# Cond block and Mamba block on 8 cores: another prologue (k and wo products in plain fp32, weight casts on ScalarE, softmax sums by the exponential, new loads)

**Trace summary.** One profiled execution on the slowest core, in us unless ns is written; L12 is line 12 of the kernel. 1 busy time (PEld: TensorE's weight loads), 2 busy tenths in 40 slices (PEclk: granted clock), 3 DMA queues, 4 the chain that ended last, 5 costly groups with the idle time before them and its releaser, 6 DMA issues.

```text
span 400.1 us, 2777 instructions; the slowest of 8 cores (391.3 to 400.1 us)
## 1 busy us (share of the span) xinstructions
PE 306.4 (77%) x880; PEld 161.1 (40%) x880; DVE 355.1 (89%) x349; ACT 163.1 (41%) x240; POOL 239.7 (60%) x136
## 2 busy tenths in 40 slices
PE   6689379575699997576986668978867969667786
PEld 5457268564577742122322223324323324222242
DVE  5788987879949949989999999999999999999942
ACT  1223033363034346524584536476466345233200
POOL 3661994529300002676787897888878967877710
PEclk9698959988969999987999999999998999998999
DMA  7999999970000009980000000000000000000002
GB/s 175 256 308 225 344 323 303 286 220 0 2 1 1 0 8 174 296 265 0 0 0 0 2 1 0 0 0 1 0 0 2 0 0 0 0 0 1 2 0 105
DMA packets 12126, 33.00 MB, mean 82 GB/s; under 512 B 1776, under 2 KB 1904, under 8 KB 12112
## 3 DMA queue, kind: packets, MB, share of 16 engines
q1 hardware_dynamic: 12112, 32.83, 28.5%
HBM read 31.71 MB, written 1.11 MB: 82 GB/s over the span
## 4 chain that ended last, share of the span: by engine, by line
DVE 39%; issue 22%; PE 20%; DMA 8%; ACT 4%; POOL 4%; SPq 3%; DVEq 0%; ACTq 0%; POOLq 0%
DVE arena L855 15%; DVE arena L811 13%; PE bankA L288 6%; DMA arena<-bc_d 5%; PE bankA L280 3%; DVE arena L633 3%; DMA arena<-in_wk 3%; SPq L257 2%; ACT bankA L589 2%; POOL wq_lo L899 2%; PE bankA L450 2%; PE bankB L387 2%; PE bankB L450 2%; DVE sT_lo L646 2%; POOL wk_lo L899 1%
## 5 line engine op out<-in xcount | busy, mean ns | idle before, releaser
L948 POOL TENSOR_TENSOR arena<-arena 128x1024 f32<-128x1024 f32 x63 | 150.9, 2395 | 93.8 <-DVE arena L855 90.5
L462 PE MATMUL bankB<-arena,ident 128*128 128x512 f32 x252 | 127.5, 643 | 56.8 <-POOL arena L948 47.9
L855 DVE TENSOR_TENSOR_SCAN arena<-bankA,arena 128x1024 f32<-128x1024 f32 x64 | 145.7, 2278 | 0.1
L589 ACT ACTIVATE bankA<-arena,neg_a 128x511 f32<-128x511 f32 x128 | 83.1, 681 | 108.0 <-DVE arena L855 107.7
L462 PEld LDWEIGHTS bankB<-arena,ident 128*128 128x128 f32 x252 | 46.7, 199 | 136.3 <-POOL arena L948 79.7
L811 DVE TENSOR_TENSOR arena<-bankB,arena 128x1024 f32<-128x1024 f32 x64 | 77.1, 1204 | 2.3 <-DMA arena<-bc_d 2.0
L633 DVE SCALAR_TENSOR_TENSOR arena<-arena 128x1024 f32<-128x1024 f32 x16 | 29.1, 1851 | 1.9 <-issue 1.9
L398 PE MATMUL bankB<-arena,w_inz 128*128 128x512 f32 x64 | 29.3, 600 | 0.9 <-ACT arena L546 0.9
L771 DVE SCALAR_TENSOR_TENSOR arena<-bankA,cols,arena 128x511 f32<-128x511 f32 (+2 forms) x24 | 17.9, 748 | 4.3 <-ACT arena L537 3.7
L888 POOL TENSOR_TENSOR rstd<-mv,minus_half 128x1 f32<-128x1 f32 x12 | 8.0, 666 | 19.8 <-DVE mv L622 19.8
L398 PEld LDWEIGHTS bankB<-arena,w_inz 128*128 128x128 f32 x64 | 12.3, 194 | 17.5 <-issue 15.9
(11 more groups left out here) (150 smaller groups left out, 457.1 us busy)
## 6 DMA issues: line engine op xcount, KB each, us to landing
arena<-bc_d SPq DMA_DIRECT2D x14, 512.0 KB, 14.7
arena<-in_w_emb SPq DMA_DIRECT2D x4, 1024.0 KB, 22.9
arena<-in_w_ada SPq DMA_DIRECT2D x4, 1024.0 KB, 26.2
w_inx<-in_w_inx SPq DMA_DIRECT2D x1, 2048.0 KB, 25.5
arena<-in_w_gate SPq DMA_DIRECT2D x1, 2048.0 KB, 25.6
w_inz<-in_w_inz SPq DMA_DIRECT2D x1, 2048.0 KB, 13.3
arena<-in_w_out SPq DMA_DIRECT2D x1, 2048.0 KB, 13.0
arena<-in_x SPq DMA_DIRECT2D x4, 256.0 KB, 4.3
```

The source lines that it names most:

```text
L462: mm = pe.matmul(ybank, ident[:, :], work[u % WR][:, n, :], start=(k == 0 and n == 0), stop=(u in (LAST - 1, c * UN + UN - 1) and n == NU ...
L589: e = act.activation(dA[u % len(dA)][:, n, 1:T], dt[:, c % DTS, 1:T], ACT.Exp, scale=neg_a[:, s:s + 1])
L855: dve.tensor_tensor_scan(w, dA[u % len(dA)].rearrange("p n t -> p (n t)"), w, 0.0, ALU.mult, ALU.add).then_inc(S["scanned"], 1)
L948: pool.tensor_tensor(work[u % WR], work[u % WR], c_bc[:, NU * k:NU * (k + 1), :], ALU.mult).then_inc(S["hc_done"], 1)
```

**Starting point.**

| | us |
|---|---|
| median of 3 runs (400.68 to 402.61) | 402.42 |
| the profiled execution: time, span of its slowest core | 401.88, 400.1 |
| spans of the 8 cores | 391.3 to 400.1 |
| busy in the span: PE, DVE, ACT, POOL | 306.4, 355.1, 163.1, 239.7 |

**Computes.**

```python
# b = 8 sequences, T = 512, D = 512, DI = 1024, N = 16 states, R = 64
def layer0(x, emb, src_mask, ...):
    xn = _ln(x, ln_w, ln_b)
    q = xn @ Wq + bq
    k = xn @ Wk + bk + (1.0 - src_mask) * -1000000.0
    q = softmax(q.reshape(b, t, h, dh), axis=-1)
    k = softmax(k.reshape(b, t, h, dh), axis=1)
    v = ((xn @ Wv + bv) * src_mask).reshape(b, t, h, dh)
    att = einsum('bnhd,bnhl->bhdl', k, v)
    y = einsum('bnhd,bhdl->bnhl', q, att).reshape(b, t, d)
    scale, shift = split((silu(emb) @ W_emb + b_emb)[:, None, :], 2, axis=2)
    hh = silu(_ln(y, ln2_w, ln2_b) * (1.0 + scale) + shift) @ W_out + b_out
    return x + hh
def layer1(x, c, ...):
    shift, scale, gate = split(silu(c) @ ada_w.T + ada_b, 3)
    xn = _layernorm(x, ln_g, ln_b) * (1.0 + scale) + shift
    x_in, z = split(xn @ in_proj_w.T, 2)
    u = silu(causal depthwise conv of x_in, 4 taps)
    dt_r, B, C = split(u @ x_proj_w.T, [R, R + N])
    dt = softplus(dt_r @ dt_proj_w.T + dt_proj_b)
    h = h * exp(dt * A) + dt * u * B            # step by step over T
    y = (sum over N of h * C + u * D_param) * silu(z)
    return x + gate * (y @ out_proj_w.T)
```

**Change tried.** k and wo are used as plain fp32 with one product each. ScalarE casts `wq_hi` and `wv_hi`. All rows that are spread over partitions (cond, mask, three biases) arrive as one row and are spread by TensorE and copied out by ScalarE. The q exponential is made by head with the maximum as its bias and gives the sum. Weights are laid out in memory so that a partition's part is contiguous. The order of loads, of the embedding and ada products, and of GpSimd's work is another.

```diff
# SyncE: loads
-            by_rows = lambda a, k: a.rearrange("(k p) n -> p k n", k=k)
+            by_rows = lambda a, k: a.rearrange("p (k n) -> p k n", k=k)
...
-            sp_.dma_start(maskrow, on_all(d["mask"])).then_inc(S["mask_in"], 16)
             sp_.dma_start(wq, by_rows(d["wq"], DT)).then_inc(S["wq_in"], 16)
-            sp_.dma_start(cond_bc, d["cond_row"].to_broadcast([P, C])).then_inc(S["cond_in"], 16)
+            sp_.dma_start(wv, by_rows(d["wv"], DT)).then_inc(S["wv_in"], 16)
...
+            sp_.wait_ge(S["v_mm"], TT)
             sp_.dma_start(w_gate, by_rows(d["w_gate"], DT)).then_inc(S["wgate_in"], 16)
-            sp_.wait_ge(S["v_mm"], TT)
-            sp_.dma_start(w_inz, by_rows(d["w_inz"], DT)).then_inc(S["winz_in"], 16)
...
# which embedding (emb) and ada products stand where on VectorE
-        ADA_BEHIND_V, ADA_BEHIND_Y = [[], [0], [1, 2], [3, 4, 5]], [6, 7]
+        EMB_BEFORE_K = 4
+        ADA_BEHIND_V, ADA_BEHIND_Y = [[], [0], [1], [2]], [3, 4, 5, 6, 7]
# TensorE
+            pe.wait_ge(S["rows_in"], 16)
+            for r in range(4):
+                pe.matmul(bankB[:, r, :], ident[0:1, 0:1].to_broadcast([1, P]), rows[:, r * D:(r + 1) * D], start=True, stop=True).then_inc(S["rows_mm"], 1)
...
-            pe.wait_ge(S["wk_hi"], 1)
+            pe.wait_ge(S["wk_in"], 16)
+            pe.wait_ge(S["rows_sb"], 6)
             for k in range(DT):
-                pe.wait_ge(S["xnT_hi"], k + 1)
+                pe.wait_ge(S["xnT_sb"], k + 1)
                 for m in range(DT):
-                    high(bankB[:, m, :], block_of(wk_hi, m), rows_of(xnT_hi), k)
-            pe.wait_ge(S["wk_lo"], DT)
-            for m in range(DT):
-                low(bankB[:, m, :], (block_of(wk_lo, m), rows_of(xnT_hi)), (block_of(wk_hi, m), rows_of(xnT_lo)), DT,
-                    S["xnT_lo"] if m == 0 else None).then_inc(S["kT_mm"], 1)
+                    mm = pe.matmul(bankB[:, m, :], wk[:, k, m * P:(m + 1) * P], xnT[:, k, :], start=(k == 0), stop=(k == DT - 1))
...
# wo: the products of hi and lo parts go (as for k), and
+            pe.wait_ge(S["wo_in"], 16)
+            for t in range(TT):
+                for k in range(DT):
+                    if t == 0:
+                        pe.wait_ge(S["sT_done"], k + 1)
+                    mm = pe.matmul(bankA[:, t, :], sT[:, k, t * P:(t + 1) * P], wo[:, k, :], start=(k == 0), stop=(k == DT - 1))
+                mm.then_inc(S["wo_mm"], 1)
# ScalarE
+            for r, (out, function) in enumerate(((cond_bc[:, 0:D], ACT.Silu), (cond_bc[:, D:2 * D], ACT.Silu), (maskrow, ACT.Identity),
+                                                 (bq_bc, ACT.Identity), (bv_bc, ACT.Identity), (bo_bc, ACT.Identity))):
+                act.wait_ge(S["rows_mm"], r + 1)
+                act.activation(out, bankB[:, r % 4, :], function).then_inc(S["rows_sb"], 1)
...
+            for name, hi, w in (("wq", wq_hi, wq), ("wv", wv_hi, wv)):
+                act.wait_ge(S[name + "_in"], 16)
+                act.activation(hi, w, ACT.Identity).then_inc(S[name + "_hi"], 1)
...
             for t in range(TT):
-                act.wait_ge(S["q_shift"], t + 1)
-                act.activation(q_sb[:, t, :], q_sb[:, t, :], ACT.Exp).then_inc(S["q_exp"], 1)
+                act.wait_ge(S["q_max"], t + 1)
+                for h in range(HEADS):
+                    q = q_sb[:, t, h * DH:(h + 1) * DH]
+                    act.activation(q, q, ACT.Exp, bias=nqmax[:, t, h:h + 1], accum_out=qsum[:, t, h:h + 1]).then_inc(S["q_exp"], 1)
...
-            act.activation(wo_hi, wo, ACT.Identity).then_inc(S["wo_hi"], 1)
# VectorE
-            high_weights("wk", wk_hi, wk)
             two_parts(xnT_hi, xnT_lo, xnT, S["xnT_sb"], S["xnT_hi"], S["xnT_lo"])
-            high_weights("wq", wq_hi, wq)
...
-            high_weights("wv", wv_hi, wv)
...
-                matvec(embv, w_emb, 3 + t, emb_in, S["emb_done"])
+                matvec(embv, w_emb, EMB_BEFORE_K + t, emb_in, S["emb_done"])
...
-            two_parts(sT_hi, sT_lo, sT, S["sT_done"], S["sT_hi"], S["sT_lo"])
# GpSimd: wk_lo, wo_lo and the q shift go, x + b_out moves behind q's normalisation, and
-            low_weights("winx", winx_lo, w_inx, winx_hi)
-            for t in range(TT):
+            for t in range(TT):
+                pool.wait_ge(S["winx_hi"], t + 1)
+                pool.tensor_tensor(winx_lo[:, t, :], w_inx[:, t, :], winx_hi[:, t, :], ALU.subtract).then_inc(S["winx_lo"], 1)
                 inverse_root(2, t)
```

More of the change, by code:

```diff
@@ L26, in build @@
     PAIRS = HEADS // 2
-    KC = d["cond_row"].shape[1] // P
-    C = KC * P
-    DI = d["w_out"].shape[0]
+    C = d["rows"].shape[1] - 4 * D
+    DI = d["w_dt"].shape[1]
     CT = DI // P
@@ L106, in build @@
         bq_bc, bv_bc, bo_bc, maskrow = (place(n, D) for n in ("bq", "bv", "bo", "mask"))
+        rows = place("q", C + 4 * D)[0:1, :]
         gate_bc = place("gate", D)
@@ L114, in build @@
         W2 = CT * (D + XP) + DI
-        assert W2 + max(WD, 2 * NU * T) <= 2 * DT * C
-        wk_hi, wq_hi = tiled(part("wk_hi", WD, "w_inx"), DT), tiled(part("wq_hi", WD, "w_inx", WD), DT)
+        assert W2 + 2 * NU * T <= 2 * DT * C
+        wq_hi = tiled(part("wq_hi", WD, "w_inx"), DT)
         wv_hi, xnT_hi = tiled(part("wv_hi", WD, "w_inz"), DT), tiled(part("xnT_hi", TD, "w_inz", WD), DT)
-        wo_hi, sT_hi = tiled(part("wo_hi", WD, "w_emb", W2), DT), tiled(part("sT_hi", TD, "xn"), DT)
         winx_hi, xmT_hi = tiled(part("winx_hi", DT * DI, "wk"), DT), tiled(part("xmT_hi", TD, "wv"), DT)
-        wk_lo, wq_lo, wv_lo, wo_lo = (tiled(part(n + "_lo", WD, n), DT) for n in ("wk", "wq", "wv", "wo"))
+        wq_lo, wv_lo = (tiled(part(n + "_lo", WD, n), DT) for n in ("wq", "wv"))
         winx_lo, xmT_lo = tiled(part("winx_lo", DT * DI, "w_inx"), DT), tiled(part("xmT_lo", TD, "wo"), DT)
-        xnT_lo, sT_lo = tiled(part("xnT_lo", TD, "xnT"), DT), tiled(part("sT_lo", TD, "ekT"), DT)
+        xnT_lo = tiled(part("xnT_lo", TD, "w_gate"), DT)
         b_bc, c_bc = tiled(place("w_ada", N * T), N), tiled(place("wk", N * T), N)
@@ L253, in _ @@
             sp_.wait_ge(S["ada_done"], 2 * DT)
-            rows = d["bc_d"].rearrange("n t -> (n t)").rearrange("(a m) -> a m", a=1)
+            bc_rows = d["bc_d"].rearrange("n t -> (n t)").rearrange("(a m) -> a m", a=1)
             for part, g in [pg for g in range(2, NG) for pg in (("C", g - 2), ("B", g))] + [("C", NG - 2), ("C", NG - 1)]:
@@ L257, in _ @@
                 sp_.dma_start(bc[:, g * GN:(g + 1) * GN, :],
-                              rows[:, (first + g * GN) * T:(first + (g + 1) * GN) * T].to_broadcast([P, GN * T])).then_inc(s[g], 16)
+                              bc_rows[:, (first + g * GN) * T:(first + (g + 1) * GN) * T].to_broadcast([P, GN * T])).then_inc(s[g], 16)
             for t in range(TT):
@@ L309, in _ @@
                 pe.transpose(bankB[:, 0, 0:P], ident[:, :], ident[:, :])
+            pe.wait_ge(S["rows_in"], 16)
+            for r in range(4):
+                pe.matmul(bankB[:, r, :], ident[0:1, 0:1].to_broadcast([1, P]), rows[:, r * D:(r + 1) * D], start=True, stop=True).then_inc(S["rows_mm"], 1)
+            for r in (4, 5):
+                pe.wait_ge(S["rows_sb"], r - 3)
+                pe.matmul(bankB[:, r - 4, :], ident[0:1, 0:1].to_broadcast([1, P]), rows[:, r * D:(r + 1) * D], start=True, stop=True).then_inc(S["rows_mm"], 1)
             to_columns(bankA, xn, S["xn_done"], S["xnT_mm"])
-            pe.wait_ge(S["wk_hi"], 1)
+            pe.wait_ge(S["wk_in"], 16)
+            pe.wait_ge(S["rows_sb"], 6)
             for k in range(DT):
-                pe.wait_ge(S["xnT_hi"], k + 1)
+                pe.wait_ge(S["xnT_sb"], k + 1)
                 for m in range(DT):
-                    high(bankB[:, m, :], block_of(wk_hi, m), rows_of(xnT_hi), k)
-            pe.wait_ge(S["wk_lo"], DT)
-            for m in range(DT):
-                low(bankB[:, m, :], (block_of(wk_lo, m), rows_of(xnT_hi)), (block_of(wk_hi, m), rows_of(xnT_lo)), DT,
-                    S["xnT_lo"] if m == 0 else None).then_inc(S["kT_mm"], 1)
+                    mm = pe.matmul(bankB[:, m, :], wk[:, k, m * P:(m + 1) * P], xnT[:, k, :], start=(k == 0), stop=(k == DT - 1))
+                    if k == DT - 1:
+                        mm.then_inc(S["kT_mm"], 1)
             pe.wait_ge(S["wq_hi"], 1)
+            pe.wait_ge(S["xnT_hi"], DT)
+            pe.wait_ge(S["xnT_lo"], DT)
             pe.wait_ge(S["wq_lo"], DT)
@@ L358, in _ @@
             to_columns(bankB, y_sb, S["yn_done"], S["yT_mm"])
-            pe.wait_ge(S["wo_hi"], 1)
-            for k in range(2):
-                pe.wait_ge(S["sT_hi"], k + 1)
-                for t in range(TT):
-                    high(bankA[:, t, :], block_of(sT_hi, t), rows_of(wo_hi), k)
-            pe.wait_ge(S["sT_hi"], DT)
-            for t in range(TT):
[L366 to L371, removed]
+            pe.wait_ge(S["wo_in"], 16)
+            for t in range(TT):
```

(42 more changed lines are left out.)

36 lines of the change are left out of this document (11 added, 25 removed).

**Effect.** The kernel now needs 3.0% less time.

| | before | after |
|---|---|---|
| median, us | 401.55 (4 runs, 400.32 to 402.61) | 389.56 (4 runs, 388.26 to 390.24) |
| ratio | | 0.9697, 95% interval 0.9661 to 0.9734 |
| profiled execution: time, span of the slowest core | 401.88, 400.1 | 388.26, 386.4 |
| spans of the 8 cores | 391.3 to 400.1 | 380.3 to 386.4 |
| busy PE, DVE, ACT, POOL on the slowest core | 306.4, 355.1, 163.1, 239.7 | 322.9, 335.0, 175.4, 220.1 |

The account below looks back on a forecast made before the run. The prediction took the prologue, a chain of short waits among all compute engines, to pass its delay whole to the unchanged scan. Its terms: 402.4 - 12 - 3 - 5 = 382.4, told as 382 us, range 375 to 390.

Parts of the forecast that it names:

- Up to the v products: Prologue up to v: 12 us earlier, mainly since v's start no longer waits 8.88 us for weights split behind other work.
- The 3 us for quicker embedding products: Before v: with less GpSimd work, VectorE's embedding products come nearer an undisturbed 1.22 us, about 3 us more gained.
- The k product: At k: 16 fp32 products at 0.86 against three times 0.23, +2.9 us, but no wait for high and low parts.
- From v to y: Between v and y: three products (6.02 us) move behind y, half given back to small exponentials; net 3 us.
- 14 us of small exponentials: ScalarE behind v: 32 exponentials, each near 0.27 and 0.185 us for reading the sum, about 14 us in all.
- From y to the in-projection: At the output product: sT's low-part wait of 6.75 us goes, plain fp32 gives back 2.9 us; net 5 us.
- The delay passes whole to the scan: Prologue to scan: the prologue's delay passes whole to the unchanged scan, so how much earlier the in-projection starts counts.
- The way to a slower kernel: Both fp32 products: lower clock makes 32 take 1.72 us instead of 0.86, 27.5 us more, 410 us; chance of slower 0.02.

**Why the direction was right and the size 8 us too large.**

The main cause of the 12.0 us is that VectorE no longer stands between y and the output product: with the output product in plain fp32, sT needs no high and low part, and three of the ada products (128x1024 each, with a sum) can move from behind v to behind y, where they run beside TensorE. The kernel before, given only these two parts and the later addition of b_out, started its in-projection at 97.4 us, against 109.6 before and 96.7 with the whole change (medians of the eight cores; the 97.4 on another chip): 12.2 of 12.9 us. In time it gained 5.5 us there (393.4 against 398.9), since its clock fell to 0.73 to 0.81 behind the output product; so the cause is shown for the start of the in-projection, and that all of it reaches the time was seen only on the first chip, that of the 12.0 us. The late addition alone left the start at 109.2 us in the median, though it brought the last core from 112.9 to 110.1. The late addition and the moved products without the plain product left it at 107.3, since sT's casts then waited for five products and collided with GpSimd. Moving the products back in the changed kernel cost about 3 us of that start. Whether the late addition is needed beside the other two is not shown.

The prediction's steps, against the medians of the eight cores' traces:

- *Up to the v products, 12 us: wrong, the step that failed.* Measured were 3.7 us at their start (49.6 to 45.9), 8 us less, as much as the whole forecast was too large. The step took one core's wait of 8.88 us ahead of v as the price, and read it as work on weights queued on VectorE and GpSimd. It was a wait of GpSimd for b_out to land, and of the slowest core: it landed there at 39.5 us, against 33.5 on the quickest. There v started at 52.5 us, while the median was 49.6. The wait did go; q's later start took part of it back. The step expected q to start as early as before or earlier, and it started 1.2 us later in the median and 5.4 on that core. The prediction had left out the six row products that now stand ahead of the transposes of xn: they end between 13.2 and 16.6 us, so that k starts 2.5 us later. Loading these rows as before instead started the in-projection 2.2 us earlier at a like clock. The 3 us for quicker embedding products could not add to it either. Those on VectorE did get quicker, all sixteen products of both kinds from 1.85 to 1.53 us on average, but TensorE now ran without a break from k to the end of v, and its own products set when v starts.
- *What that wait was worth is another matter.* With the wait for b_out taken away alone, v ended at 58.0 us, 7.0 earlier, and y started only 0.7 earlier, because seven products of 1.7 to 2.3 us stood on VectorE in front of it. These took so long because the late addition now ran on GpSimd beside them. Only the last core gained, 2.8 us at the in-projection. A wait that is not the last one in its stretch is worth little by itself.
- *The length of the v product, which the prediction left out: it became 2.1 us shorter.* It took 15.3 us before and 13.2 after. Before, TensorE came out of the wait at the lower level of its clock (granted 0.50 on the slowest core, where four products took 1.91 us instead of 1.07).
- *The k product, +2.9 us for 16 fp32 products at 0.86 us: too small.* It took 15.75 us on the slowest core, 0.98 each, and TensorE's clock was lower behind it. The changed kernel with k split as before took 388.1 us (two runs) on a chip where the change took 397.3, and started its in-projection 5.7 us earlier, so there this part costs 6 to 9 us.
- *From v to y, 3 us: the size came out by luck.* The distance fell from 9.6 to 7.1 us, 2.5. The step took 6.02 us for three moved products (it called them embedding products; the ones that moved are ada products) and gave half of it back to 14 us of small exponentials. Both terms were too large. The exponentials came to 10.6 us and hid: with the softmax as before, on another chip at the same mean clock of 0.89, the in-projection started 0.8 us earlier, not later. And moving the three products back cost 1.9 us at y.
- *From y to the in-projection, 5 us: right.* The distance fell from 35.1 to 30.4 us, 4.7. What this step did not see is that its part is also what makes the moved products free. Splitting wo again in the changed kernel put the in-projection's start back by 9.3 us (part of it from an addition on GpSimd beside VectorE).
- *The delay passes whole to the scan: right on that chip.* 12.9 us at the in-projection, 12.5 at the first scan step, 12.0 in the time.
- *The way to a slower kernel, both plain products at the lower clock level, 27.5 us more: it did not come.* They took 15.75 and 15.13 us. But the clock counted in another way. On another chip the changed kernel gained only 2 to 3 us (397.3 against 399.0, a ratio of 0.9926), and from 33 to 145 us its cores were granted 0.73 to 0.81. No core of it reached a mean clock of 0.925 over a whole run there, and the kernel before did in most. There 47 us passed between the in-projection and the first scan step, against 42.5.

On the other chips stretches at about 0.81 mostly followed the plain products. From 45 to 60 us, behind the k product, all eight cores of the changed kernel stood at 0.81 on one chip, six of eight on another with the ada products back behind v, four of eight on the third with the rows loaded as before, and none of the kernel with k split (0.89 to 1.00) or of the kernel before with the plain output product (1.00). From 120 to 145 us, behind the output product, six of eight cores with k split and all eight of the kernel before with the plain output product stood at 0.81, but in the quickest run with k split, 385.59 us, six cores had a mean clock of 0.946 or more. Without any plain product of k or wo it was none of eight with the late addition alone and two of eight with the moved products as well. With k plain and the output product split it was again all eight. That the plain products bring the lower clock is what these pairs suggest; no run isolates it from TensorE's being fuller. The chip counts too: on the first one the changed kernel was back at 0.95 to 1.00 between 45 and 60 us. The Trainium skill, page "TensorE: Matmul & The Clock Gate", Part 1, tells of a peak-current limit that holds all cores of a die at 13/16 of the clock; 13/16 is 0.8125, and the traces' 0.81 agrees. That all cores of a die stand there together does not hold here: in the kernel before with the late addition and the moved products, cores 4 and 5 were granted 0.81 from 45 to 60 us and cores 6 and 7 of the same die 1.00. No run here shows what sets the limit.

What stays open: how much plain k costs on the first chip, since the kernel with k split did not run there, and why the chips differ. On the other chips the three parts named as the cause took 393.4 us (two runs) and the whole change 397.3, where the kernel before took 398.9 and 399.0, so the rest of the change seems to cost there. The new memory layout, ScalarE's casts and the load order were not tried one by one; by the comparison with the three parts, they, the k product, the spreads and the softmax bring 0.7 us at the in-projection when taken together, as gains and losses that nearly cancel.

**What to carry to other kernels.**

Before a wait is priced, ask what stands behind it on every engine: take it away in thought and read the next engine's list up to the stage that counts. Here the gain came from freeing the one engine whose list was full, and from giving the work taken off its path a place beside a long product. Ask also what a wait is made of: here it was a transfer's landing, and no engine made quicker would have shortened it. Read the waits of all cores and not only of the slowest, whose wait may be its own; and when TensorE is filled with fp32 products, look at the granted clock in all the stages behind, and on more than one chip.

**What the hardware showed that was not expected.**

- The granted clock has long stretches at 0.81 as well as at 1.00. Eight fp32r products of 512 columns took 2.10 us in them and 1.81 outside. On one chip the changed kernel stood there or below on all eight cores from 33 us to about 170.
- A product with a contraction of one row costs as much as a full one. On core 1 of the changed kernel the first four row spreads took 0.92 us each at a granted clock of 1.00, where a full fp32 product takes 0.86; the last two took 1.79 each at 0.50. On three other cores all six took about 1.8, which is the pace of 0.50. The sixteen transposes behind them kept that pace too (3.67 us, against 1.91 for sixteen like them later), although these stretches read 1.00 there. So a reading of 1.00 is not proof of the full pace; the duration of a known instruction is.

The timeline of TensorE on core 1 and its stretches (length, busy us of TensorE, granted clock, DMA share, GB/s), and then the timeline on core 5:

```profile
6.02 3.81 PE L304 MATMUL bankB<-arena,ident 1*128 1x512 f32 x8
9.68 3.57 PE L307 MATMUL bankB<-arena,ident 1*128 1x512 f32 x4
```

```profile
6.00:9.60 3.60, 3.60 (x9) 1.00 1.06 303
9.70:13.00 3.30, 3.30 (x5) 0.50 1.01 330
```

```profile
6.02 7.19 PE L304 MATMUL bankB<-arena,ident 1*128 1x512 f32 x8
```

- VectorE beside GpSimd: a product with two operands in SBUF took 2.28 us instead of 1.22, a cast of 128x512 2.5 us instead of 0.43, and an addition of 128x8 numbers up to 2.3 us instead of 0.16. The Trainium skill, page "SBUF — State Buffer", section "SBUF: two separate sides", calls the port pair that the two engines share an exclusive lock, held for a whole instruction; the rows agree, as the small addition then lasts about as long as GpSimd's subtraction of 2.3 to 2.7 us.
